# Head sums of a two-layer RWKV block: whole-array products against four 64x64 quarters, two chunks at a time

### What does this kernel compute?

```python
r = (xr @ Wr.T).reshape(b, l, h, s_)
k = (xk @ Wk.T).reshape(b, l, h, s_)
v = (xv @ Wv.T).reshape(b, l, h, s_)
g = jax.nn.silu(xg @ Wg.T)
...
def step(s, rkvw):
    r_t, k_t, v_t, w_t = rkvw
    a = k_t[..., :, None] * v_t[..., None, :]
    out = jnp.einsum('bhi,bhij->bhj', r_t, u * a + s)
    s = a + w_t[..., :, None] * s
    return (s, out)
...
og = group_norm_of_each_head(out) * gn_w + gn_b
x1 = x + og * g @ Wo.T
# then a feed-forward part: Wfk, relu and square, Wfv, gated by sigmoid(Wfr)
```

### Which lines change?

The sums of two chunks are done together. Each chunk's 128 partitions are cut into two halves of 64 rows. HEAD is block diagonal, so a half needs only a 64x64 block of it. Chunk 0 of a pair keeps its halves (quarters row 0/column 0 and row 64/column 64 of the array, to bank EX0); chunk 1 is crossed (row 64 to column 0, row 0 to column 64, to bank EX1). So the sums of the second chunk, which are always those of channel groups 2 and 3, come out with their 64-partition halves exchanged. V, the gate, the group norm's weights and Wo are laid out that way for these groups by the host, and the states of these groups are masked by a crossed HEAD. Chunks of levels 1 to 3 are reordered so that the two of a pair belong to groups 0 and 1, and 2 and 3; the single chunk of level 0 is split in two halves of 256 columns. TensorE and VectorE now step through 9 pairs and not through 17 chunks: VectorE waits for both sums, multiplies twice, then reduces twice, with the second intermediate in ST3; TensorE begins a pair when both banks of the former one are used; GpSimd writes a product buffer when the pair that used it is summed.

```diff
-        CONST = sb("CONST", [P, 2 * P + 3])
+        CONST = sb("CONST", [P, 3 * P + 3])
+        HEAD_OF = (HEAD, HEAD_CROSSED)
...
+        CHUNKS = [(-1, 0, BANK), (-1, BANK, BANK), (0, 0, BANK)]
+        for i in range(1, PAIR_LEVELS):
             m = 1 << i
             nb = BANK // (m * m)
-            CHUNKS += [(i, k, nb) for k in range(0, U // (2 * m), nb)]
+            half = U // (4 * m)
+            CHUNKS += [(i, h * half + k, nb) for k in range(0, half, nb) for h in range(2)]
+        PAIRS = [(0, 1), (2, 2)] + [(c, c + 1) for c in range(3, NCH, 2)]
...
# GpSimd, products
-                        pool.wait_ge(s["pairs_summed"], n * NCH + FORMER[c] + 1)
+                        pool.wait_ge(s["pairs_summed"], n * SUMS + 4 * PAIR_OF[FORMER[c]] + 4)
...
# TensorE, sum_pairs
-                for c in range(lo, hi):
-                    i = CHUNKS[c][0]
-                    pe.wait_ge(s["product_ready"], n * NCH + c + 1)
-                    if c >= 2:
-                        pe.wait_ge(s["pairs_used"], n * NCH + c - 1)
-                    if i < 0:
-                        for j in range(2):
-                            last = nc.tensor.matmul(EX[c % 2][:, j * BT:(j + 1) * BT], HEADU[:, 2 * c + j, :],
-                                                    PR[BUFFER[c]][:, j * BT:(j + 1) * BT], start=True, stop=True)
-                    else:
-                        last = nc.tensor.matmul(EX[c % 2][:, :], HEAD, PR[BUFFER[c]][:, :], start=True, stop=True)
-                    last.then_inc(s["pairs_summed"], 1)
+                for p in range(lo, hi):
+                    i = CHUNKS[PAIRS[p][0]][0]
+                    pe.wait_ge(s["product_ready"], n * NCH + PAIRS[p][1] + 1)
+                    if p >= 1:
+                        pe.wait_ge(s["pairs_used"], n * USES + 2 * p)
+                    pe.sem_inc(s["sums_begun"], 1)
+                    wide = BT if i <= 0 else BANK
+                    for j in range(2 if i < 0 else 1):
+                        for h, r in ((0, 0), (1, 1), (0, 1), (1, 0)):
+                            rows, to = slice(64 * r, 64 * r + 64), 64 * (r ^ h)
+                            lo_col = h * BT if i == 0 else j * BT
+                            heads = HEADU[rows, 2 * h + j, rows] if i < 0 else HEAD[rows, rows]
+                            last = nc.tensor.matmul(EX[h][to:to + 64, j * BT:j * BT + wide], heads,
+                                                    PR[BUFFER[PAIRS[p][h]]][rows, lo_col:lo_col + wide], start=True, stop=True)
+                            if i >= 0 or j == 1:
+                                last.then_inc(s["pairs_summed"], 1)
...
# TensorE, one tile: where the sums stand
-                    sum_pairs(m, 0, 2)
+                    sum_pairs(m, 0, 1)
                 square(PO, W["Wfk"], MX[0], s["fk_ready"], HALVES[0])
-                    sum_pairs(m, 2, 4)
+                    sum_pairs(m, 1, 2)
                 square(PO, W["Wfk"], MX[0], s["fk_ready"], HALVES[1])
-                    sum_pairs(m, 4, 5)
+                    sum_pairs(m, 2, 3)
-                by_rows(PM, MX[1], W["Wfr"], s["fr_ready"], (0,))
-                    sum_pairs(m, 5, 6)
-                by_rows(PM, MX[1], W["Wfr"], s["fr_ready"], (1,))
-                    sum_pairs(m, 6, 7)
+                by_rows(PM, MX[1], W["Wfr"], s["fr_ready"])
+                    sum_pairs(m, 3, 4)
                     turn_v(m)
-                    sum_pairs(m, 7, 8)
                     hidden(p, lp)
-                    sum_pairs(m, 8, 10)
+                    sum_pairs(m, 4, 5)
                         mix(p, F_W)
-                    sum_pairs(m, 10, 11)
+                    sum_pairs(m, 5, 6)
                         mix(p, F_K)
-                    sum_pairs(m, 11, 12)
                 wfv_part(n, 0, 0)
-                    sum_pairs(m, 12, 13)
+                    sum_pairs(m, 6, 7)
                 wfv_part(n, 0, 1)
-                    sum_pairs(m, 13, 14)
                     turn_first_k(m)
+                    sum_pairs(m, 7, 8)
                 wfv_part(n, 1, 0)
-                    sum_pairs(m, 14, 16)
                 wfv_part(n, 1, 1)
-                    sum_pairs(m, 16, NCH)
+                    sum_pairs(m, 8, 9)
...
# VectorE, use_pairs
+                    dve.wait_ge(s["pairs_summed"], n * SUMS + 4 * p + 4)
+                    for j in range(2):
+                        if i < 0:
...
+                        elif i == 0:
+                            cols = slice(j * BT, (j + 1) * BT)
+                            nc.vector.tensor_tensor(RD[:, cols], EX[j][:, 0:BT], values[:, cols, 0], ALU.mult).then_inc(s["pairs_used"], 1)
+                        else:
+                            _, k0, nb = CHUNKS[PAIRS[p][j]]
+                            nc.vector.tensor_tensor(QBS[j]..., EX[j]..., values..., ALU.mult).then_inc(s["pairs_used"], 1)
+                    for j in range(2 if i > 0 else 0):
+                        _, k0, nb = CHUNKS[PAIRS[p][j]]
+                        dve.wait_ge(s["pairs_used"], n * USES + 2 * p + j + 1)
+                        last = nc.vector.tensor_reduce(out=part[:, k0:k0 + nb, :], in_=QBS[j]..., axis=AX.X, op=ALU.add)
...
+                    dve.wait_ge(s["pairs_used"], n * USES + 2 * p + 2)
+                    settle()
...
# VectorE, one tile
-                hmask = HEAD.unsqueeze(1).broadcast_to([P, C // 2, P])
+                hmask = [hd.unsqueeze(1).broadcast_to([P, C // 2, P]) for hd in HEAD_OF]
...
-                    if t == QUADS - 1:
+                    if t == 3:
                         dve.wait_ge(s["part_ready"], n + 1)
...
# host
+    def square(name, w):
+        if name in ("Wv", "Wg"):
+            return crossed(w.T)
+        return crossed(w).T if name == "Wo" else w.T
```

More of the change, by code:

```diff
@@ L63, in build @@
         VEC = sb("VEC", [P, NL, NV, G])
-        CONST = sb("CONST", [P, 2 * P + 3])
-        IDENT, HEAD = (CONST[:, i * P:(i + 1) * P] for i in range(2))
-        LMASK, EPS, ZERO = (CONST[:, 2 * P + i:2 * P + i + 1] for i in range(3))
+        CONST = sb("CONST", [P, 3 * P + 3])
+        IDENT, HEAD, HEAD_CROSSED = (CONST[:, i * P:(i + 1) * P] for i in range(3))
+        LMASK, EPS, ZERO = (CONST[:, 3 * P + i:3 * P + i + 1] for i in range(3))
+        HEAD_OF = (HEAD, HEAD_CROSSED)
         HEADU = sb("HEADU", [P, G, P])
@@ L125, in flat @@
             return t[:, :, :, :].rearrange("p g b t -> p (g b t)")
-        CHUNKS = [(-1, 0, BANK), (-1, BANK, BANK)]
-        for i in range(PAIR_LEVELS):
+        CHUNKS = [(-1, 0, BANK), (-1, BANK, BANK), (0, 0, BANK)]
+        for i in range(1, PAIR_LEVELS):
             m = 1 << i
             nb = BANK // (m * m)
-            CHUNKS += [(i, k, nb) for k in range(0, U // (2 * m), nb)]
+            half = U // (4 * m)
+            CHUNKS += [(i, h * half + k, nb) for k in range(0, half, nb) for h in range(2)]
         NCH = len(CHUNKS)
+        PAIRS = [(0, 1), (2, 2)] + [(c, c + 1) for c in range(3, NCH, 2)]
+        NP = len(PAIRS)
+        SUMS, USES = 4 * NP, 2 * NP
+        PAIR_OF = [next(p for p, cs in enumerate(PAIRS) if c in cs) for c in range(NCH)]
         BUFFER = [c % 3 if c < 6 else (c - 3) % 5 for c in range(NCH)]
@@ L166, in build @@
         ST_FORMER = [max((u for u in range(t) if ST_OF[u] == ST_OF[t]), default=None) for t in range(NTURN)]
+        QBS = [QB[:, :], ST[3][:, :, :].rearrange("p c j -> p (c j)")]
         KTS = [flat(SQ), KT[:, :, :].rearrange("p c t -> p (c t)")]
@@ L181, in build @@
             k_copied v_copied r_copied g_done decay_done
-            scaled halves_copied product_ready pairs_summed pairs_used part_ready pairs_joined
+            scaled halves_copied product_ready sums_begun pairs_summed pairs_used part_ready pairs_joined
             vt_ready vt_copied kt_ready kt_copied kv_ready_0 kv_ready_1 kv_ready_2 kv_ready_3 kv_masked carry_used applied_0 applied_1 applied_2 applied_3 state_done
@@ L696, in tile @@
                 last.then_inc(s["carry_used"], 1)
-                pe.wait_ge(s["pairs_used"], (n + 1) * NCH)
+                pe.wait_ge(s["pairs_used"], (n + 1) * USES)
                 pe.wait_ge(s["kv_masked"], n * NTURN + 2)
@@ L785, in tile @@
                 pe.wait_ge(w_loaded["Wfr"], (l + 1) * 16)
-                by_rows(PM, MX[1], W["Wfr"], s["fr_ready"], (0,))
+                by_rows(PM, MX[1], W["Wfr"], s["fr_ready"])
                 if nxt:
-                    sum_pairs(m, 5, 6)
-                by_rows(PM, MX[1], W["Wfr"], s["fr_ready"], (1,))
-                if nxt:
-                    sum_pairs(m, 6, 7)
+                    sum_pairs(m, 3, 4)
                     turn_v(m)
-                    sum_pairs(m, 7, 8)
                 pe.wait_ge(w_loaded["Wfv"], (l + 1) * 16)
@@ L838, in _ @@
             pe.wait_ge(s["state_done"], 1)
-            sum_pairs(0, 0, 5)
+            sum_pairs(0, 0, 3)
             turn_v(0)
             hidden(1, 0)
-            sum_pairs(0, 5, 10)
+            sum_pairs(0, 3, 5)
```

(84 more changed lines are left out.)

### Where does the old version spend its time?

The page is one execution under the profiler, slowest core; times in us unless marked ns, Lnnn a source line. Parts: engine busy times, 40 slices in busy tenths (PEclk is TensorE's granted clock), DMA queues, the critical chain, the costliest instruction groups (busy, mean ns, idle before and its releaser), DMA issues.

```text
span 1005.8 us, 14530 instructions
## 1 busy us (share of the span) xinstructions
PE 916.9 (91%) x5552; PEld 645.9 (64%) x5552; DVE 668.9 (66%) x1143; ACT 309.6 (31%) x494; POOL 302.0 (30%) x196
## 2 busy tenths in 40 slices
PE   3987799999999999999999999999999999989567
PEld 2674387755867578755867578755867578646434
DVE  3337864788458974789478974788458974778340
ACT  2033214342143314332143314332154314232201
POOL 0425311452025431352025431352025431351000
PEclk9697799999999999999999999999999999999769
DMA  9300000000000003300011110000000000000000
GB/s 343 127 1 0 1 2 1 0 1 0 0 0 0 0 3 103 107 1 2 1 42 43 43 43 1 0 1 21 0 0 0 0 23 1 1 0 22 1 0 22
DMA packets 4930, 24.03 MB, mean 24 GB/s; under 512 B 592, under 2 KB 1232, under 8 KB 2704
## 3 DMA queue, kind: packets, MB, share of 16 engines
q1 hardware_dynamic: 4880, 23.34, 6.3%
HBM read 21.24 MB, written 2.10 MB: 23 GB/s over the span
## 4 chain that ended last, share of the span: by engine, by line
PE 60%; DVE 26%; issue 12%; ACT 1%; DVEq 1%; POOL 0%; DMA 0%; POOLq 0%; SPq 0%; ACTq 0%
PE PT L511 17%; DVE QB L988 5%; PE PO L520 5%; PE PM L520 5%; DVE RD L997 5%; PE EX L642 4%; PE PO L511 4%; PE EX L632 4%; PE PO L657 4%; PE PM L511 3%; DVE KB L970 3%; PE EX L583 2%; PE PT L611 2%; DVE MX L930 2%; PE PM L569 2%
## 5 line engine op out<-in xcount | busy, mean ns | idle before, releaser
L286 POOL TENSOR_TENSOR PR<-RB,KB 128x512 f32<-128x512 f32 x80 | 99.1, 1249 | 127.8 <-DVE WT L972 55.6
L254 POOL TENSOR_TENSOR MX<-MX,XA 128x1024 f32<-128x1024 f32 x32 | 69.4, 2181 | 205.9 <-DVE MX L943 168.5
L632 PE MATMUL EX<-PR,CONST 128*128 128x512 f32 x160 | 87.3, 648 | 15.1 <-DVE QB L988 7.8
L988 DVE TENSOR_TENSOR QB<-EX,VB 128x512 f32<-128x512 f32 x112 | 77.0, 687 | 27.1 <-PE EX L632 23.7
L280 POOL TENSOR_TENSOR PR<-RB,KB 128x512 f32<-128x512 f32 x16 | 37.7, 2379 | 124.9 <-DVE SQ L896 90.8
L1068 DVE TENSOR_TENSOR ST<-EX,CONST 128x512 f32<-128x512 f32 x64 | 41.9, 686 | 48.9 <-PE EX L642 48.7
L997 DVE TENSOR_REDUCE RD<-QB 128x64 f32<-128x512 f32 (+2 forms) x104 | 71.4, 686 | 3.6
L313 POOL TENSOR_TENSOR X<-X,MX 128x1024 f32 (+1 forms) x8 | 18.9, 2361 | 173.8 <-DVE MX L1011 173.8
L511 PE MATMUL PT<-MX,Wk 128*128 128x256 f32 x256 | 64.6, 398 | 0.0
L511 PE MATMUL PO<-MX,Wfk 128*128 128x256 f32 x256 | 60.5, 392 | 4.2 <-DVE MX L910 4.2
L520 PE MATMUL PO<-Wo,XM 128*128 128x512 f32 x128 | 59.3, 618 | 4.0 <-DVE XM L1112 4.0
(11 more groups left out here) (135 smaller groups left out, 1786.5 us busy)
## 6 DMA issues: line engine op xcount, KB each, us to landing
Wk<-squares SPq DMA_DIRECT2D x2, 1024.0 KB, 7.2
Wv<-squares SPq DMA_DIRECT2D x2, 1024.0 KB, 9.0
Wr<-squares SPq DMA_DIRECT2D x2, 1024.0 KB, 8.1
Wg<-squares SPq DMA_DIRECT2D x2, 1024.0 KB, 9.1
Wo<-squares SPq DMA_DIRECT2D x2, 1024.0 KB, 11.5
Wfk<-squares SPq DMA_DIRECT2D x2, 1024.0 KB, 12.4
Wfr<-squares SPq DMA_DIRECT2D x2, 1024.0 KB, 13.3
Wfv<-squares SPq DMA_DIRECT2D x2, 1024.0 KB, 14.3
```

The costliest lines, as they stand in the source:

```text
L254: nc.gpsimd.tensor_tensor(mx[:, :, :, :], mx[:, :, :, :], XA[:, :, :, 1:T + 1], ALU.add).then_inc(s["mixed"], 1)
L286: nc.gpsimd.tensor_tensor(o[:, :].rearrange("p (k t s) -> p k t s", t=h, s=h), r.unsqueeze(3).broadcast_to(shape), k.unsqueeze(2).broadcas ...
L632: last = nc.tensor.matmul(EX[c % 2][:, :], HEAD, PR[BUFFER[c]][:, :], start=True, stop=True)
L988: nc.vector.tensor_tensor(out[:, :].rearrange("p (k t s) -> p k t s", t=h, s=h), EX[c % 2][:, :].rearrange("p (k t s) -> p k t s", t=h, s= ...
```

### How fast was the old version?

| | before |
|---|---|
| device time, median of 3 runs (lowest to highest) | 1007.24 us (1006.53 to 1008.81) |
| profiled execution: its own time / span of its trace | 1007.63 us / 1005.8 us |
| granted TensorE clock, mean of the span | 0.957 |
| TensorE matmul busy | 916.9 us (91%) |
| VectorE busy | 668.9 us (66%) |
| ScalarE busy | 309.6 us (31%) |
| GpSimd busy | 302.0 us (30%) |
| chain of work that ended last, by engine | PE 60%, DVE 26%, issue 12% |
| sums with HEAD (L632), in two groups of the page and of its long form | 87.3 us + 43.5 us of PE busy time |
| sums with HEADU (L629) | 16.9 us |

### What did the forecast say?

TensorE and VectorE were both nearly full; with TensorE relieved, VectorE sets the pace. Saving 3.7 us a tile, seven times, plus some 2 us in the prologue gives 28 us, taken as 26: 981 us, range 970 to 999.

### What happened to the run time?

Change in run time: -1.7%.

| | before | after |
|---|---|---|
| device time, median (lowest to highest) | 1007.37 us (1006.53 to 1008.81) | 990.62 us (989.53 to 991.67) |
| ratio, 95% interval | | 0.9832 (0.9815 to 0.9849) |
| span of the profiled execution | 1005.8 us | 988.8 us |
| granted TensorE clock, mean of the span | 0.957 | 0.932 |
| TensorE / VectorE busy | 916.9 / 668.9 us | 888.9 / 645.3 us |

The change is 1.7% faster. The answer to the earlier trace rows after the change, in the same view: the same stretch of the same tile, which now starts 10 us earlier.

What follows compares the result with a forecast made beforehand.

Steps and rivals of the forecast that it cites:

- All four quarters overlap, so a pair costs about 1.0 us instead of 1.72: TensorE's head sums: four 64x64 products, each on its own quarter, run side by side; about 1.0 us a pair, not 1.72.
- Some 3.5 us of TensorE come back in the first half: Nine steps a tile give back some 6 us of TensorE, about 3.5 of them in the first stretch.
- Independent operations save 2.3 us of VectorE a tile: VectorE's multiplies and reductions no longer depend on their neighbour: 0.3 to 0.4 us a pair, 2.3 us over seven pairs.
- Level 0 in two halves costs 0.15 us: Splitting the level 0 chunk in two halves costs 0.15 us back in each tile.
- VectorE's waits for sums shrink by 1.5 us a tile: VectorE loses part of its waits for TensorE's sums: 1.5 us a tile net, since it now waits for both chunks.
- 3.7 us a tile, seven times: The total saving expected in each tile, 3.7 us, counted seven times.
- 2 us in the prologue: Some 2 us saved in the prologue, which has no other work to overlap.
- Some 2 us lost to GpSimd products that come late: GpSimd products come late because their buffers are freed by pairs; the allowance lowers the saving from 28 to 26 us.
- The strongest way to the other side, quarters that do not overlap (near 1100 us): Quarters with different rows and columns do not overlap: a pair takes about 3.4 us, some 14 us more a tile; slower overall 0.09.
- With overlap of two only: Milder case of the quarters failing to overlap fully on TensorE: the time ends near 1000 us.

### Why was the prediction right in direction and short in size?

The main cause of the gain: both engines that fill the stretch of the head sums got less to do there. TensorE sums two chunks in 1.02 us instead of 1.72, and VectorE's work there fell by 3.7 us a tile, but its waits for sums rose by 2.9 us, so most of that is lost inside the loop of tiles. Of the 17.0 us between the spans, 7.7 come before the product with the gate in the first tile, 6.4 from six tiles of the loop and 2.9 behind them. With the quarters alone undone (each chunk one product over the whole array) the kernel took 1000.44 us instead of 990.62, so two chunks at a time with VectorE's independent operations bring some 7 us by themselves and the quarters 10 us more. With VectorE's order alone undone (each chunk multiplied, then reduced, one after the other) it took 1020.66 us: quarters and pairs without that order are slower than the kernel before, though that run also has a second wait at the end of each pair (3.03 us against 2.89 for two chunks before).

Why it was 16.8 us and not the 26 forecast: TensorE, freed early, ran into a wait of 1.54 us for VectorE in each tile of the loop, and then its clock was at half for 6.8 us. With the gap filled by three useless products the kernel took 981.70 us. That this is nearly the 981 us forecast is luck: the time before the first product with the gate gave 7.8 us there and not 2, and the six tiles 2.5 us each and not 3.7.

- *All four quarters overlap, so a pair costs about 1.0 us instead of 1.72.* Right: the next instruction starts 1.02 us after the pair's first. The Trainium skill, "TensorEngine Tiling (Array Packing)", Key Properties, says that tiles operate independently and can load weights and multiply in parallel; this trace agrees. In "PSUM Bottleneck" the same page of the Trainium skill warns that after a fourfold speed-up of TensorE the copy out of PSUM may become the bottleneck; here the speed-up is 1.7 times, and the 1.54 us that TensorE now waits are for VectorE to read the mix products (PM) out of PSUM.
- *Some 3.5 us of TensorE come back in the first half.* Right: from the first sums to the first mix product it took 25.84 us (421.15 to 446.99) and now 22.38 us (411.18 to 433.56).
- *Independent operations save 2.3 us of VectorE a tile.* Right in size: four operations of a pair take 2.55 us instead of the 2.89 us (450.53 to 453.42, before) of two chunks in turn, 2.4 us over seven pairs. The working was uneven: it set 1.44 us from the start of a chunk to the start of the next against 1.28 us from the start of two operations to their end. Start to start, two independent operations take 1.20 us, and a wait of 0.17 us at the end of each pair, which the working left out, made up for it. VectorE's time from first use of sums to the first mask, less its waits for sums, fell from 42.8 to 39.1 us. Of these 3.7 us, 0.87 are luck: one multiply (KB) took 1.56 us before, beside a product of GpSimd, and 0.69 after, since the schedule moved.
- *Level 0 in two halves costs 0.15 us.* It cost 0.06 us (0.73 to 0.79 us from its multiply to the next operation).
- *VectorE's waits for sums shrink by 1.5 us a tile.* This is the step that failed. They grew from 3.19 to 6.05 us. Of that growth, 2.20 us is the wait behind the half clock, which the prediction did not have at all: it goes away when the gap is filled. The other 0.7 us is there at full clock too: the two chunks of level 1 are both summed after the second half of Wfk, and VectorE, with nothing of the pair to do meanwhile, waits 2.96 us at one place instead of 2.04.
- *3.7 us a tile, seven times.* It came to 1.07 us a tile in the six whole tiles of the loop, and to 2.5 us (113.4 to 110.9) with the gap filled.
- *2 us in the prologue.* Much too low, and it hid part of the error above: up to the first product with the gate 7.7 us were saved. There, from its first sums on, VectorE's waits for TensorE were 0.98, 2.46, 0.53 and 1.53 us and are now 1.54 and 0.22 us, and its pairs are shorter as in the loop.
- *Some 2 us lost to GpSimd products that come late.* Not seen in the loop: there no idle time of TensorE was put down to GpSimd.
- *The strongest way to the other side, quarters that do not overlap (near 1100 us).* It did not come. With overlap of two only a pair would cost what it costs over the whole array, and near 1000 us was forecast for that; with the quarters undone it was 1000.44 us.

What stays open is what exactly makes the clock fall. The idle 1.54 us is needed: filled, the clock stays, in six tiles of six. It isn't enough: with the gap filled, TensorE later idles for 1.62 us ahead of the state products at a clock that stays at 1.00 there. Ahead of the harmful gap stand mix products with 32 rows and the quarters; whether they count was not tried.

### What carries over to other kernels?

When two engines are both nearly full in a stretch, taking work from one can merely move the waits: count the idle time that the faster engine will meet, and ask what its clock does after it. If TensorE gets a new gap, read the granted clock in windows of 2 us around it, and put other work there, even useless work as a test. VectorE's operations that don't depend on their neighbour start 0.60 us apart here and not 0.72; give them two buffers and order them by kind. And place the gain stage by stage: a total near the forecast can be two errors that cancel.

### What did the runs show of the hardware that was not expected?

- Four fp32 products on the four 64x64 quarters, with different rows and different columns and two PSUM banks, run fully side by side: 8 instructions of 512 columns in 1.02 us, where 4 of the whole array take 1.72 us. Two of the four, from different rows of the array, write to the same bank at once, to different halves of its partitions.
- An idle time of TensorE of 1.49 to 1.54 us was followed by 6.8 us at 1.2 GHz in each of six tiles (in a seventh stretch the idle time was 4.40 us); 1.6 us of added work in these six gaps made the whole kernel 9 us faster.
- A VectorE multiply of 512 columns took 1.55 us instead of 0.69 while GpSimd ran a product; it ended 0.55 us after that product did (442.09 and 441.54). Its place moves with each change of the schedule. It is not so beside every GpSimd operation: at 403.69 us after the change the same multiply took 0.69 us beside the GpSimd products of the u term, and what decides was not tried.
